# The chunk-inverse stage of an fp32 delta-rule and expert layer: its seam to the long filter, the place of the gates, the grams that are held, and the queue of the top blocks

## The diff under test

- The long filter's first seven output parts stay on GpSimd's queue. The last part and the three k tiles move to SyncE's queue, with semaphores of their own.
- In the next block GpSimd issues its first k load ahead of the two initial fills of `T`, and spreads these and the zeroing of `half` among the k loads.
- The gates' clamp and the products with Wo move on VectorE from before round 0 to behind round 3.
- Three more steps' grams keep buffers of their own (`HELD`), so 20 grams are formed again rather than 32 (`AGAIN`). They go where the filter's output stood, so ScalarE waits for the filter's stores before the first of them.
- The four loads of `top` for each step move from SyncE to GpSimd, and TensorE waits for them at the second product of a step (`carried`) rather than the first (`joined`).
- The loads of the delta scan's first step come three steps earlier in SyncE's program.

```diff
@@ long_filter, gpsimd
-            for y in range(NX // XG):
+            for y in range(NX // XG - 1):
...
-                if y == NX // XG - 2:
-                    for n in range(len(m.kT)):
-                        pool.dma_start(m.kT[n][:]...).then_inc(m.kT_in[n], 16)
@@ long_filter, sync
+            sp.wait_ge(mm_done, NG_ - 4)
+            for n in range(len(m.kT)):
+                sp.dma_start(m.kT[n][:]...).then_inc(m.kT0_in[n], 16)
+            y = NX // XG - 1
+            for i in two:
+                sp.wait_ge(ev_done[i], (y + 1) * XG // 2)
+            sp.dma_start(m.fl_d[y]..., fl[y % RF][0:NA]...).then_inc(m.fl_last, 16)
@@ chunk_inverses
+    HELD = (2 * ST, 2 * ST + 1, 2 * ST + 2)
+    AGAIN = (ST, ST + 1, ST + 2, ST + 3, 3 * ST - 1)
...
+        A += [sb(f"ci_A{i}", [P, B, H, P]) for i in HELD]
...
+        def again(y):
+
+            if y < BT // 2:
+                return (NT + 2 * y, NT + 2 * y + 1)
+            y -= BT - 2
+            return (NT + BT + 2 * y, NT + BT + 2 * y + 1) if y in two else ()
@@ sync: load_diag, load_blocks, first_step, the loop over steps
-                if p == 1:
-                    sp.wait_ge(clamp_done, 1)
...
-                for n in two:
-                    for a in two:
-                        sp.dma_start(top[i][a * Q:(a + 1) * Q, n],
-                                     m.inv_d[t, 2 * n, 2 * a:2 * a + 2]...).then_inc(blocks_in[i], 16)
...
-                sp.wait_ge(z_done, 3 * YT)
+                sp.wait_ge(z_done, 2 * YT)
...
-                if q == 3 * ST + 1:
+                if q == 2 * ST + 2:
                     first_step()
@@ gpsimd
+            def load_top(q):
+                i, t = q % RB, step(q)
+                if q >= RB:
+                    pool.wait_ge(x_done, (q - RB + 1) * 2)
+                for n in two:
+                    for a in two:
+                        pool.dma_start(top[i][a * Q:(a + 1) * Q, n],
+                                       m.inv_d[t, 2 * n, 2 * a:2 * a + 2]...).then_inc(top_in[i], 16)
...
-            init(0)
-            init(1)
             for n in range(KB, TB + KB):
                 load_k(n)
-                if n - KB < RB:
-                    pool.memset(half[n - KB], 0.0).then_inc(zero_done, 1)
+                if n == KB:
+                    init(0)
+                if n == 2 * KB:
+                    init(1)
+                if 0 <= n - 2 * KB < RB:
+                    pool.memset(half[n - 2 * KB], 0.0).then_inc(zero_done, 1)
             init(2)
+            for i in range(m.RF):
+                pool.wait_ge(m.fl_store[i], 16 * len(range(i, D // CF - 1, m.RF)))
+            pool.wait_ge(m.fl_last, 16)
+            for q in range(RB):
+                load_top(q)
             for p in range(1, NP):
                 put_inverse(p)
...
+                pool.wait_ge(T_out[p], 32)
+                for q in range(p * ST, (p + 1) * ST):
+                    load_top(q)
@@ tensor
-                    pe.wait_ge(blocks_in[q % RB], 16 * 8 * (q // RB + 1))
+                    pe.wait_ge(blocks_in[q % RB], 16 * 4 * (q // RB + 1))
...
             def carried(y):
                 q, c = y // 2, y % 2
                 pe.wait_ge(Y_done, y + 1)
+                if c == 0:
+                    pe.wait_ge(top_in[q % RB], 16 * 4 * (q // RB + 1))
...
-                    if y - 2 < RA // 2:
-                        for i in two:
-                            gram(NT + 2 * (y - 2) + i)
+                    for n in again(y - 2):
+                        gram(n)
@@ vector: the gates' clamp and wog, moved from before the loop over rounds to behind it
...
             for p in range(NP):
...
+            dve.wait_ge(Tt_done, NP)
+            sign = Ad[1][:]...
...
+            dve.wait_ge(wog_done, KD)
```

More of the change, by code:

```diff
@@ L784, in _ @@
                                fl[y % RF][0:NA].rearrange("p i c -> p (i c)")).then_inc(store[y % RF], 16)
-                if y == NX // XG - 2:
-                    for n in range(len(m.kT)):
-                        pool.dma_start(m.kT[n][:].rearrange("p b a c -> p b (a c)"),
-                                       m.kqT_d.rearrange("(b t) p c -> t p b c", b=B)[n, :, :, 0:2 * P])\
-                            .then_inc(m.kT_in[n], 16)
         @block.sync
@@ L804, in _ @@
                 load_toep(sp, m, g)
+            sp.wait_ge(mm_done, NG_ - 4)
+            for n in range(len(m.kT)):
+                sp.dma_start(m.kT[n][:].rearrange("p b a c -> p b (a c)"),
+                             m.kqT_d.rearrange("(b t) p c -> t p b c", b=B)[n, :, :, 0:2 * P]).then_inc(m.kT0_in[n], 16)
+            y = NX // XG - 1
+            for i in two:
+                sp.wait_ge(ev_done[i], (y + 1) * XG // 2)
+            sp.dma_start(m.fl_d[y].rearrange("b (n i) c -> (b n) (i c)", i=WIN),
+                         fl[y % RF][0:NA].rearrange("p i c -> p (i c)")).then_inc(m.fl_last, 16)
         @block.tensor
@@ L921, in chunk_inverses @@
         prod = [sb(f"ci_prod{i}", [P, 512]) for i in two]
+        wo = sb("ci_wo", [P, KD, D])
+        onw = sb("ci_onw", [P, 1])
         half = [m.eup[:].rearrange("p k e i -> p (k e i)")[:, i * B * H * DK:(i + 1) * B * H * DK]
@@ L937, in chunk_inverses @@
         A_done = sem("ci_A_done")
-        gate_step = sem("ci_gate_step")
-        clamp_done = sem("ci_clamp_done")
         wo_in = sem("ci_wo_in")
@@ L951, in chunk_inverses @@
         Ad3_in = sem("ci_Ad3_in")
-        kT2_in = [sem(f"ci_kT2_in{i}") for i in range(KB)]
         blocks_in = [sem(f"ci_blocks_in{i}") for i in range(RB)]
+        top_in = [sem(f"ci_top_in{i}") for i in range(RB)]
         y_done = sem("ci_y_done")
@@ L969, in held, with consumed @@
             q = y // B
-            return A[q % ST if q // ST < 3 else ST + q % ST], q, BO[y % B]
+            return A[q if q in HELD else q % ST if q // ST < 3 else ST + q % ST], q, BO[y % B]
         def grown(n):
             if n >= NT:
-                q = (n - NT + BT) // B
+                q = AGAIN[(n - NT) // B]
                 return A[q % ST], q, BO[n % B]
             q = n // B
-            return A[q % ST if q < ST else ST + q % ST], q, BO[n % B]
+            return A[q if q < ST or q in HELD else ST + q % ST], q, BO[n % B]
+        def again(y):
[3 more added lines that the diff above has]
+            return (NT + BT + 2 * y, NT + BT + 2 * y + 1) if y in two else ()
+        def consumed(n):
+            x = n - NT if n < NT + BT else n - NT - BT + 2 * BT - B
+            return x // 2 + 1
         def rows_of(d, t0, n):
@@ L1018, in load_k @@
                 sp.dma_start(kT[n % KB][:].rearrange("p b a c -> p b (a c)"),
-                             m.kqT_d.rearrange("(b t) p c -> t p b c", b=B)[t, :, :, 0:2 * P]).then_inc(kT2_in[n % KB], 16)
+                             m.kqT_d.rearrange("(b t) p c -> t p b c", b=B)[t, :, :, 0:2 * P]).then_inc(m.kT0_in[n % KB], 16)
             def load_blocks(q):
@@ L1031, in load_blocks @@
                 block_of = lambda d, g: d[t, g].rearrange("b h r c -> r (b h) c")
-                for n in two:
-                    for a in two:
-                        sp.dma_start(top[i][a * Q:(a + 1) * Q, n],
-                                     m.inv_d[t, 2 * n, 2 * a:2 * a + 2].rearrange("b h r c -> r (b h) c"))\
-                            .then_inc(blocks_in[i], 16)
                 if q >= RB:
@@ L1064, in put_link @@
                         .then_inc(link_out[q % RK], 16)
-            sp.dma_start(prod[1][:].rearrange("p (k n) -> p k n", k=KD), w.Wo.rearrange("(k p) n -> p k n", p=P))\
-                .then_inc(wo_in, 16)
+            sp.dma_start(wo[:], w.Wo.rearrange("(k p) n -> p k n", p=P)).then_inc(wo_in, 16)
             for i in two:
-                sp.dma_start(prod[0][i * DK:(i + 1) * DK, 0:1], w.o_norm_w.unsqueeze(1)).then_inc(wo_in, 16)
+                sp.dma_start(onw[i * DK:(i + 1) * DK, :], w.o_norm_w.unsqueeze(1)).then_inc(wo_in, 16)
             for p in range(3):
@@ L1077, in _ @@
             for i in range(m.RF):
-                sp.wait_ge(m.fl_store[i], 16 * len(range(i, D // CF, m.RF)))
+                sp.wait_ge(m.fl_store[i], 16 * len(range(i, D // CF - 1, m.RF)))
+            sp.wait_ge(m.fl_last, 16)
             for q in range(RB):
@@ L1084, in _ @@
                 put_half(q)
-                if TB + KB + q < TB + 2 * ST:
+                if KB + q < len(AGAIN):
                     load_k(TB + KB + q)
@@ L1118, in put_inverse @@
                 pool.dma_start(rows_of(m.invT_d, FIRST[p], ST), Tt[:].rearrange("p e r c -> p (e r c)")).then_inc(T_out[p], 16)
+            def load_top(q):
[5 more added lines that the diff above has]
+                        pool.dma_start(top[i][a * Q:(a + 1) * Q, n],
+                                       m.inv_d[t, 2 * n, 2 * a:2 * a + 2].rearrange("b h r c -> r (b h) c"))\
+                            .then_inc(top_in[i], 16)
             for s in m.early_sems:
                 pool.sem_clear(s)
-            init(0)
```

(66 more changed lines are left out.)

## The program it belongs to

```python
# B, L, D, H = 4, 2048, 256, 4; all fp32
ga = (2 * (ga >= 0) - 1) * jnp.maximum(jnp.abs(ga), 0.25)
gb = (2 * (gb >= 0) - 1) * jnp.maximum(jnp.abs(gb), 0.25)
...
fl = _fir(vh, fir_long)                       # 31 taps: the long filter
...
k = _l2norm(k); v = v * beta[..., None]; kb = k * beta[..., None]
T = jnp.where(tri, 0.0, -(kb @ jnp.swapaxes(k, -1, -2)))
for i in range(1, chunk):
    T = T.at[..., i, :].add(jnp.einsum('...j,...jl->...l', T[..., i, :], T))
T = T + jnp.eye(chunk, dtype=T.dtype)
u = T @ v
w = T @ kb
def step(S, xs):                              # the scan over chunks
    qi, ki, ui, wi = xs
    u2 = ui - wi @ S
    ...
...
o = o * jax.lax.rsqrt(jnp.mean(o * o, -1, keepdims=True) + 1e-05) * o_norm_w
return o.reshape(b, l, H * DV) @ Wo
x = x + ga * attention(h)
```

## Where the time went without the edit

| what | value |
|---|---|
| median of 3 runs | 2573.79 us (2555.36 to 2577.54) |
| profiled execution, its own time | 2565.11 us |
| its span | 2563.3 us, 41749 instructions |
| busy: TensorE, VectorE, ScalarE, GpSimd | 92%, 65%, 42%, 24% of the span |
| mean granted TensorE clock | 0.944 of full speed |
| block of the chunk inverses in the span | about 541.7 to 784.5 us |
| its 62 steps of each VectorE product and subtraction | 69.4 us and 65.4 us, 124 each |

### One profiled run, no edit

How to read it: one execution, slowest core, us unless ns; L and a number is a source line. 1 busy time by engine, 2 the same in 40 slices (tenths; PEclk the granted TensorE clock), 3 DMA queues, 4 the chain that set the end, 5 groups by cost and what they waited for, 6 DMA issues and landing times.

```text
span 2563.3 us, 41749 instructions
## 1 busy us (share of the span) xinstructions
PE 2369.7 (92%) x14570; PEld 1647.0 (64%) x14570; DVE 1654.4 (65%) x4354; ACT 1088.6 (42%) x2254; POOL 616.7 (24%) x417
## 2 busy tenths in 40 slices
PE   6899997657787999989999999999999999999998
PEld 4466665656676888846666666666666666666665
DVE  4587886449933566545676676767667666766675
ACT  2578876346652222224424433442443344344331
POOL 2145554031101111221221221223122122312210
PEclk9999998776567999989999999999999999999999
DMA  5457556978877676530210220221022022202000
GB/s 166 165 167 212 177 168 188 274 199 202 223 179 240 195 237 206 155 103 4 58 32 27 58 59 1 58 58 40 19 59 58 1 58 58 58 1 58 9 9 9
DMA packets 376823, 272.14 MB, mean 106 GB/s; under 512 B 200226, under 2 KB 334306, under 8 KB 374418
## 3 DMA queue, kind: packets, MB, share of 16 engines
q1 hardware_dynamic: 371986, 243.85, 33.8%
q0 software_dynamic: 4640, 25.73, 3.1%
HBM read 168.60 MB, written 100.93 MB: 105 GB/s over the span
## 4 chain that ended last, share of the span: by engine, by line
PE 43%; DVE 9%; issue 3%; POOL 2%; ACT 0%; DVEq 0%; POOLq 0%; ACTq 0%
PE mx_dn L2028 16%; PE mx_up L2014 15%; DVE mx_acc L2342 4%; PE mx_m L1964 4%; PE mx_m L1991 2%; POOL mx_rms L1920 2%; PE mx_m L1968 1%; PE mx_m L2005 1%; DVE hl L2250 1%; DVE mx_st L2240 1%; DVE hl L2225 1%; DVE hl L2214 1%; DVE mx_rms L2219 1%; PE mx_m L1999 1%; PE mx_m L1984 1%
## 5 line engine op out<-in xcount | busy, mean ns | idle before, releaser
L2342 DVE SCALAR_TENSOR_TENSOR mx_acc<-mx_dn,mx_comb,mx_acc 128x256 f32<-128x256 f32 x1024 | 424.2, 477 | 356.4 <-PE mx_dn L2028 352.5
L2028 PE MATMUL mx_dn<-mx_edn,mx_hs 128*128 128x256 f32 x2048 | 487.7, 381 | 0.0
L2014 PE MATMUL mx_up<-mx_h2T,mx_eup 128*128 128x512 f32 x1024 | 484.3, 595 | 0.0
L2028 PEld LDWEIGHTS mx_dn<-mx_edn,mx_hs 128*128 128x128 f32 x2048 | 384.4, 190 | 145.6 <-issue 91.2
L2116 ACT ACTIVATE mx_hs<-mx_up 128x512 f32<-128x512 f32 x320 | 190.9, 597 | 625.6 <-PE mx_up L2014 624.9
L2014 PEld LDWEIGHTS mx_up<-mx_h2T,mx_eup 128*128 128x128 f32 x1024 | 190.9, 190 | 156.1 <-issue 145.2
L674 DVE SCALAR_TENSOR_TENSOR cv_acc<-cv_pre,conv_w,cv_acc 128x512 f32<-128x512 f32 x288 | 215.6, 750 | 72.5 <-ACT cv_acc L596 65.5
L537 PE MATMUL cv_pj<-cv_hT,wqkv 128*128 128x512 f32 x384 | 179.6, 598 | 9.1 <-ACT cv_acc L596 8.1
L712 POOL TENSOR_TENSOR rn<-cv_ss,half_pow 128x8 f32 x64 | 127.5, 1992 | 13.2 <-POOL cv_ss L708 13.2
L1906 POOL TENSOR_TENSOR mx_st<-mx_tmp,root_pow 128x24 f32<-128x24 f32 x30 | 124.6, 4170 | 20.2 <-DVE mx_tmp L2168 20.2
L1677 ACT ACTIVATE ds_U<-ds_ups 64x256 f32<-64x256 f32 x64 | 24.2, 378 | 237.0 <-PE ds_ups L1541 237.0
(11 more groups left out here) (293 smaller groups left out, 3880.6 us busy)
## 6 DMA issues: line engine op xcount, KB each, us to landing
kqT_d<-cv_kqc SPq DMA_DIRECT2D x16, 1024.0 KB, 8.6
vf_d<-cv_vf SPq DMA_DIRECT2D x16, 1024.0 KB, 5.3
fl_toep<-taps_d SPq DMA_DIRECT2D x32, 392.0 KB, 7.0
ds_kqT<-kqT_d SPq DMA_DIRECT2D x10, 1024.0 KB, 6.0
fl_v<-vf_d SPq DMA_DIRECT2D x8, 1216.0 KB
ci_kT<-kqT_d POOLq DMA_DIRECT2D x19, 512.0 KB, 5.6
fl_d<-fl_out POOLq DMA_DIRECT2D x8, 1029.0 KB, 7.7
xin<-_attn_hidden_states_dram SPq DMA_DIRECT2D x16, 512.0 KB, 4.3
```

Source lines behind the costliest of these rows:

```text
L2014: ins = pe.matmul(up_ps[x % 2][:], lhs, h2T[i][:, k, :], start=(k == 0), stop=(k == KD - 1))
L2028: ins = pe.matmul(dn_ps[(i + n) % 2][:, j, :], hs[x % 4][:, j * P:(j + 1) * P], rhs, start=(x == 0 and j % 2 == 0) or x >= NS, stop=(x >= ...
L2342: ins = dve.scalar_tensor_tensor(out=acc[i][:, j, :], in0=dn_ps[(i + n) % 2][:, j, :], scalar=comb[i][:, j, e:e + 1], in1=acc[i][:, j, :], ...
```

## Expected

The prediction took a chain from GpSimd's last filter store through VectorE's four rounds to the last turns as the limit, not TensorE. It summed 13 + 3 + 5 + 3 = 24 us from near 2569 to 2545 us, between 2528 and 2563.

## Timing with the edit

The kernel now needs 0.71% less time.

| | before | after |
|---|---|---|
| median of 11 runs | 2561.98 us (2552.90 to 2577.54) | 2541.30 us (2534.76 to 2560.54) |
| ratio, 95% interval | | 0.9929 (0.9901 to 0.9956) |
| span of the profiled execution | 2563.3 us | 2536.1 us |
| mean granted TensorE clock | 0.944 | 0.954 |

The kernel became 20.7 us faster by the medians (0.8%; 0.7% by the ratio), 2541.3 us against a forecast of 2545.

The account below looks back on a forecast made before the run.

Parts of the forecast that it names:

- The two outcomes: Whole kernel: faster by over 1% had chance 0.52, within 1% had 0.44; slower by over 1% had 0.04.
- The base of 2569 us: Starting time the gain was taken from, near 2569 us, between the median and the profiled run before the change.
- The step on the seam: Block entry: last filter store on SyncE, GpSimd's seventh still holding the entry; 6 us of TensorE's 13 us wait saved.
- The step on the k tile: Before the rounds: fourth k tile 6.86 us late because GpSimd fills `T` first; the new order removes this.
- The step on the gates: Before round 0: gates end just before it starts, 1.64 us left, so they must leave for the rest to count.
- The step on the last turns' start: After the rounds: without SyncE's 3.17 us on top loads, last turns begin about 3 us earlier yet.
- The prediction's condition: Last turns' start: the 3 us hold provided the turns before keep up; 12 fewer grams help.
- The step that failed: the last turns: Last turns: link stores behind the top loads held ScalarE for 4.93 us; 5 us of gain counted.
- The forecast's 3 us for the scan's start: Delta scan's start: loading its first step earlier gives half of the 7.10 us wait, say 3 us.
- What the prediction feared: 64 top loads on GpSimd land late, stopping TensorE some 3 us in each of 16 steps: 2579 us.
- the rounds: VectorE's four rounds: together they start and end about 13 us earlier.

## Review

### Why the forecast time held, and which of its steps missed

The measured gain is 20.7 us (2561.98 to 2541.30, ratio 0.9929, interval 0.9901 to 0.9956); the forecast was 24 us, 2545 in 2528 to 2563. The two outcomes that the prediction held about even, faster by over 1% and within 1%, lie on both sides of 26 us, and the measured gain is within 1%, as was the forecast's own sum, though it gave the other side the larger chance. The base of 2569 us was 7 us above the median of the runs and the gain 3.3 us too large, so that 2545 lies 3.7 us from the measured time.

**The main cause: what stands ahead of the rounds.** VectorE's four rounds take 149 us with and without the change and run without a gap of more than 0.04 us, so what lets them start earlier moves all behind them. Round 0 started 17.6 us earlier, at 560.7 rather than 578.3. With only this part of the change put into the kernel before, the time fell from 2558.8 to 2545.5 us (ratio 0.994, 0.9919 to 0.996), and round 0 started 15.9 us earlier. With only this part taken out of the changed kernel, the time was 2553.6 us, and round 0, the last turns and the scan came 11 to 12 us later. The top loads, the held grams and the early scan loads together were worth the remaining 5 us (8 by the ratio of 0.9968, 0.9944 to 0.9993). The 12 grams that are no longer formed again were not tested alone.

**The step on the seam was right.** The prediction said that GpSimd's queue holds the block's entry until its last store has landed, that the seventh store would hold it after the change, and counted 6 us. The time from the last eviction to the block's first instruction fell from 11.5 to 4.4 us. With that one store back on GpSimd's queue it was 8.8 us, and the rounds and the scan came 5 us later in the trace. The timed runs do not resolve those 5 us. The traces also show that it is the landing that counts. In all eight kernels TensorE began the block 0.6 to 0.8 us after GpSimd's last store had landed (540.98 to 541.74 before, 533.05 to 533.65 after), whichever store was the last, while the time from the end of its issue went from 7.6 to 10.3 us.

**The step on the k tile was right, and its size off.** The fourth k tile no longer waited behind GpSimd's two fills; the wait of 6.86 us is gone, and one of 2.44 us came at the next tile, which now stands behind the first fill. From the entry to round 0 the time fell by 9.5 us, 2.5 more than the forecast's 7, and with the seam the rounds started 16.5 us earlier, counted from the filter's end, rather than 13. About 2 us of the 9.5 are no part of the step: the load of round 0's diagonals, which releases the round, landed 6.4 us after its issue rather than 8.6, and over the eight traces that time went from 6.2 to 8.6.

**The step on the gates was overstated.** The prediction said that they must leave for the rest to count. Already in the kernel before it was not they that held round 0: they ended at 576.66, and the diagonals landed at 578.22. With the gates alone put back ahead of the rounds, round 0 started 3.4 us later, of which the gates account for 1.4 and a later landing of the diagonals for 1.9; the last turns started 0.5 us later, and the time was 2540.6 us, as without. Without the gates VectorE sits idle for 14.16 us waiting for the first diagonals, and the gates, which took 13.3 us before, fill most of that gap.

**The step on the last turns' start was right in sign and half as large as measured.** Forecast were 3 us beyond the rounds' gain, measured 6.8. With the top loads back on SyncE the last turns started 7.9 us later, and the time was 2.5 us longer by the medians, which the intervals do not resolve. From round 3's transposing copy to the last turns' first product it took 25.4 to 28.8 us in the three kernels with these loads on SyncE's queue and 16.3 to 23.4 in the five with them on GpSimd's. The prediction's condition, that the turns before keep up, decided it. The first product stands behind 14 filler matmuls whose result nothing reads, and TensorE starts them when it has ended the turn before: at 745.09 in the kernel before (the line below), at 720.92 in the changed one.

```profile
745.09 8.37 PE L1160 MATMUL ci_yps<-wr,ident 128*128 128x256 f32 x28
```

The Trainium skill, in "DMA: Bandwidth & Descriptors", section "Issuing engines are not separate DMA queues", says that transfers started by several engines run on the same 16 DMA engines, and that this saves only the time of issuing; the trace agrees in so far as SyncE had spent 3.17 us on the issue of a step's four top loads, and these landed no sooner on GpSimd's queue (median 3.2 us after their issue, 2.7 before).

**The step that failed: the last turns.** The prediction counted 5 us of gain in them, because the top loads no longer stood ahead of the link stores on SyncE's queue. Up to the first instruction of the scan's block they grew instead, from 31.1 to 40.4 us. Two things were wrong.

First, the top loads had cost the last turns next to nothing. In the kernel before, SyncE issued them while it would have waited anyway: the loads of a step's blocks need the buffer that a half store frees, and wait for it to land. The half store below, issued at 752.04, landed 3.6 us later; the four top loads were issued in that time, and the block loads began at 755.70.

```profile
752.04 0.61 SPq L1057 DMA_DIRECT2D half_d<-mx_eup  x1
752.69 2.60 SPq L1034 DMA_DIRECT2D ci_top<-inv_d  x4
...
755.70 0.84 SPq L1041 DMA_DIRECT2D mx_eup<-invT_d  x1
```

With the scan's first loads alone put back to their late place in the changed kernel, and the top loads still on GpSimd's queue, the turns took 31.3 us, as in the kernel before, and ScalarE's longest wait for a link store was 4.4 us rather than 4.93. The 5 us were not there.

Second, the prediction had seen that the scan's first loads come earlier, and counted only what that gives. SyncE now issues these five transfers from 737.9 to 741.0, ahead of the half store of a step whose buffer the next blocks need. That store, issued at 741.03, landed only 11.2 us later. The loads of those blocks were issued at 752.34, the link stores behind them at 754.30, and ScalarE waited 13.94 us for one of those. In the five kernels with the early loads this half store took 11.1 to 11.3 us to land and the last turns 36.3 to 42.0 us; in the three with the late loads the turns took 31.1 to 32.3. The forecast's 3 us for the scan's start were there: from its block to its first matmul it took 3.5 us before and 0.1 after. They were paid for with 9.1 us of the turns. With the loads put back the kernel took 2536.2 us (ratio 0.991, 0.9881 to 0.994), and a gain by it is not shown.

**What the prediction feared did not come.** It thought that the top loads on GpSimd's queue might land late and stop TensorE by some 3 us in each of 16 steps. All 64 landed within 2.0 to 5.8 us, and no wait of TensorE in the changed kernel's trace is put down to one of them.

**Why the sum still held: by luck.** Two terms were too small, the rounds (13 against 16.5 from the filter's end) and the last turns' start (3 against 6.8); one had the wrong sign (the last turns, 5 us gained against 9.3 lost); the scan's start was right (3 against 3.4). The misses partly cancelled: 24 us forecast, 17.5 in the traces from the filter's end to the scan's first matmul. The profiled executions stand 27.2 us apart, 6.5 us more than the medians. Of that, 7.0 us lie in the scan's first step, which took 28.6 us in the profile before and 21.6 us after; with the scan's loads late it took 22.2 and 23.6 us in two other kernels, so most of this belongs to that one execution and not to the change.

### What to carry to other kernels

Look for the longest run of work without a gap, and ask what lets it start: here 149 us of VectorE's rounds moved as one piece, and a store that another queue had yet to land and a fill ahead of a load decided when. A load that comes earlier is not free if its queue also carries the stores that free the buffers of the running stage: its place in that queue is to be read from the trace before the gain at its reader is counted. An issue that is moved off a queue gives nothing where that queue would have waited in its place anyway. And where an engine has just become free, it is worth looking whether work that is about to be moved away would fit into its new gap.

### What the runs showed of the hardware that was not expected

The time of the gates' operations depends on what GpSimd does beside them. Behind the rounds, with no fill on GpSimd, the first two took 0.69 and 1.22 us (kernel after). With the gates back ahead of the rounds, they overlap with GpSimd's fill of `T`, from 547.61 to 552.19, and the same two operations took 3.03 and 3.35 us. The first two lines are of the kernel after, the others of the kernel with the gates ahead.

```profile
711.78 0.69 DVE L1378 TENSOR_SCALAR ci_Ad<-wog 128x1024 f32<-128x1024 f32 x1
712.39 1.22 DVE L1379 SCALAR_TENSOR_TENSOR wog<-wog 128x1024 f32<-128x1024 f32 x1
```

```profile
546.95 3.03 DVE L1347 TENSOR_SCALAR ci_Ad<-wog 128x1024 f32<-128x1024 f32 x1
...
547.61 1.82 POOL L1123 MEMSET ci_T<- 128x2048 f32 x1
...
549.58 2.61 POOL L1125 TENSOR_SCALAR_AFFINE_SELECT ci_T<-ci_T 128x2048 f32<-128x2048 f32 x1 [0.15 <-POOL ci_T L1123]
549.90 3.35 DVE L1348 SCALAR_TENSOR_TENSOR wog<-wog 128x1024 f32<-128x1024 f32 x1
```

This is most of why the gates, 13.3 us long in the kernel before, took 17.1 us in that place and did not quite fit into the gap of 14.2 us. The Trainium skill, in "SBUF — State Buffer", section "SBUF: two separate sides", says that the port pair which VectorE and GpSimd share is locked for a whole instruction by whichever starts first, and the other is blocked, if VectorE's operation runs in a two-port mode, or has two inputs in SBUF while GpSimd's reads SBUF. The trace agrees in that the two operations end, at 549.98 and 553.25, only after the fills beside them, at 549.43 and 552.19. Which of them came first is open for the first pair: the operation starts 0.66 us ahead of the memset, but GpSimd was issuing a load then.

The block's entry hung on the landing of GpSimd's last store, and not on transfers of SyncE. TensorE's first instruction of the block came 0.6 to 0.8 us after that landing in all eight traces, whichever of the stores was the last, while in four of them a k tile on SyncE's queue landed only after the entry (534.82 against 532.27 in the kernel with the top loads back on SyncE). At the end of the chunk inverses, where GpSimd had long been idle and SyncE issued last, the next block began 0.65 us after the end of SyncE's last issue in the kernel before (783.86 to 784.51).
